# Value products, transposes and normalisations of the first three head groups, one head later

### What does this kernel compute?

```python
h = relu(einsum('btk,ok->bto', windows(x), W) + b)          # 5 frames of 128
h = gamma * (h - running_mean) * rsqrt(running_var + EPS) + beta

n = layernorm(h)
q, k, v = split(n @ attn_W + attn_b)                         # 16 heads of 16
scores = where(causal, k @ q.T / 4, -10000)                  # per head
out = (softmax(scores) applied to v).reshape(b, n, d) @ out_W + out_b
h = h + out

xf = layernorm(h)
probs = softmax(xf @ gate_w.T)
top_w, top_idx = top_k(probs, 4)                             # top_w normalised
h = h + sum_e combine[:, e] * expert_e(xf) + shared(xf)      # silu(x w1) * (x w3) @ w2
```

### What does the change do?

In the loop over heads, TensorE issues the products of groups 0, 1 and 2 at heads 5, 9 and 13 (before: 4, 8 and 12), and the transposes of their copies at heads 6, 10 and 14 (before: 5, 9 and 13). ScalarE's copies and VectorE's normalisations move along. In the list WORK the logits of the gate (`lg`) now come ahead of group 0's transpose (`onorm`, 0), as they do in the new order on TensorE. The last group stays after the loop. No instruction is added or left out.

```diff
 WORK = (...
-         ("conv", 2, "F"), ("onorm", 0, "E"), ("lg", 0, "R")] + [("n1t", t, "F") for t in range(NT)]
+         ("conv", 2, "F"), ("lg", 0, "R"), ("onorm", 0, "E")] + [("n1t", t, "F") for t in range(NT)]
...
-                    if X and h == 5:
+                    if X and h == 6:
                         transpose_raw(0)
...
-                    if X and h == 9:
+                    if X and h == 10:
                         transpose_raw(1)
...
-                    if X and h in (4, 8, 12):
+                    if X and h in (5, 9, 13):
                         weigh_values(h // 4 - 1)
-                    if X and h == 13:
+                    if X and h == 14:
                         transpose_raw(2)
...
-                    if X and h in (4, 8, 12):
+                    if X and h in (5, 9, 13):
                         copy_raw(h // 4 - 1)
...
-                    if X and h == 5:
+                    if X and h == 6:
                         normalise(0)
-                    if X and h == 9:
+                    if X and h == 10:
                         normalise(1)
...
-                    if X and h == 13:
+                    if X and h == 14:
                         normalise(2)
```

### What did one profiled run look like?

How to read it: one execution, slowest core, us unless ns; L and a number is a source line. 1 busy time by engine, 2 the same in 40 slices (tenths; PEclk the granted TensorE clock), 3 DMA queues, 4 the chain that set the end, 5 groups by cost and what they waited for, 6 DMA issues and landing times.

```text
span 710.7 us, 14796 instructions
## 1 busy us (share of the span) xinstructions
PE 590.7 (83%) x4416; PEld 441.9 (62%) x4416; DVE 483.1 (68%) x1712; ACT 335.0 (47%) x837; POOL 414.1 (58%) x643
## 2 busy tenths in 40 slices
PE   5957999998999989889889779998999999999000
PEld 4633655755656656557545458787889999998000
DVE  3456775786776867867867555476766777777495
ACT  1301454463463453543646255457566777776000
POOL 5330354534875956848938365546677666666474
PEclk9867999999999999999999999999999999999555
DMA  5263505717348156265189423335596555552795
GB/s 167 71 145 78 132 13 134 194 46 165 93 106 179 58 123 155 63 144 131 54 173 336 140 92 87 113 93 180 178 299 180 168 162 147 171 169 67 271 412 197
DMA packets 65503, 104.54 MB, mean 147 GB/s; under 512 B 13544, under 2 KB 52407, under 8 KB 65041
## 3 DMA queue, kind: packets, MB, share of 16 engines
q1 hardware_dynamic: 48673, 73.96, 39.0%
q0 software_dynamic: 11840, 24.98, 10.2%
q10 hardware_dynamic: 4912, 4.65, 2.0%
HBM read 60.21 MB, written 44.95 MB: 148 GB/s over the span
## 4 chain that ended last, share of the span: by engine, by line
PE 42%; POOL 14%; DVE 13%; issue 5%; ACT 3%; DMA 1%; ACTq 0%; SPq 0%; POOLq 0%; DVEq 0%
PE ex L838 13%; PE pv L846 7%; PE work L818 4%; POOL expert_rows L1520 4%; PE pv L615 4%; POOL total L1618 3%; PE mx L838 3%; PE work L651 2%; POOL P L1531 2%; DVE nmax L1176 2%; POOL rstd L1553 1%; DVE nmax L1179 1%; POOL hcur L1540 1%; PE work L631 1%; POOL resid L1548 1%
## 5 line engine op out<-in xcount | busy, mean ns | idle before, releaser
L1604 POOL DMA_INDIRECT results<-scaled,place_i x108 | 105.4, 976 | 59.9 <-issue 41.7
L1520 POOL DMA_INDIRECT expert_rows<-n,row_i x96 | 101.8, 1060 | 20.5 <-issue 18.7
L838 PE MATMUL ex<-rowsT,w_now 128*128 128x128 f32 x816 | 108.7, 276 | 3.0 <-ACT rowsT L1021 1.2
L838 PEld LDWEIGHTS ex<-rowsT,w_now 128*128 128x128 f32 x816 | 99.2, 192 | 5.8 <-issue 4.1
L1531 POOL TENSOR_SCALAR_AFFINE_SELECT P<-P 128x256 f32<-128x256 f32 x128 | 52.8, 412 | 63.0 <-ACT P L899 61.7
L1176 DVE TENSOR_REDUCE nmax<-mx 128x1 f32<-128x371 f32 x128 | 68.8, 538 | 21.2 <-PE mx L585 20.4
L846 PE MATMUL pv<-w,hidden 128*128 (+1 forms) x264 | 79.8, 384 | 2.4 <-DVE scaled L1417 1.5
L1021 ACT ACTIVATE rowsT<-work 128x256 f32<-128x256 f32 x132 | 50.6, 384 | 48.0 <-PE work L818 47.5
L897 ACT ACTIVATE P<-ex 128x371 f32<-128x371 f32 x128 | 60.8, 475 | 26.1 <-PE ex L600 24.5
L1038 ACT ACTIVATE w_now<-w 128x512 f32 x108 | 67.4, 624 | 7.2 <-PE ex L838 5.3
L1384 DVE TENSOR_TENSOR hidden<-silu,ex 128x128 f32<-128x128 f32 x108 | 31.1, 288 | 44.7 <-ACT silu L1050 44.6
(11 more groups left out here) (210 smaller groups left out, 1330.4 us busy)
## 6 DMA issues: line engine op xcount, KB each, us to landing
rows<-expert_rows SPq DMA_DIRECT2D x108, 134.5 KB, 2.2
yc<-results SPq DMA_DIRECT2D x24, 512.0 KB, 10.9
qk_scratch<-qkp SPq DMA_DIRECT2D x16, 576.0 KB, 3.9
Qs<-qk_scratch SPq DMA_DIRECT2D x96, 96.0 KB, 3.2
w<-w_in SPq DMA_DIRECT2D x3, 2176.0 KB
Ks<-qk_scratch SPq DMA_DIRECT2D x16, 288.0 KB, 5.0
Ks<-qk_scratch SPq DMA_DIRECT2D x16, 192.0 KB, 5.4
expert_rows<-n SPq DMA_DIRECT2D x24, 128.0 KB, 4.4
```

Source lines behind the costliest of these rows:

```text
L838: mm = pe.matmul(hid_place(j)[:, units], w, rowsT[:, j % 2, 128 * c:128 * (c + 1)], start=(c == 0), stop=(c == KC - 1))
L1520: nc.gpsimd.indirect_dma_start(out=expert_rows, out_offset=bass.IndirectOffsetOnAxis(ap=row_i[0:ROWS[t], n:n + 1], axis=0), in_=n2[0:ROWS[ ...
L1604: nc.gpsimd.indirect_dma_start(out=results, out_offset=bass.IndirectOffsetOnAxis(ap=place_i[:, u:u + 1], axis=0), in_=scaled[:, u, :], in_ ...
```

### How long did it take before?

| | before |
|---|---|
| median of 3 runs | 714.73 us (714.16 to 716.32) |
| profiled execution, its own time | 712.47 us |
| its span | 710.7 us |
| TensorE matmul busy | 590.7 us (83%) |
| VectorE busy | 483.1 us (68%) |
| GpSimd busy | 414.1 us (58%) |
| ScalarE busy | 335.0 us (47%) |
| mean granted TensorE clock | 0.938 of full speed |

### What was predicted before the run?

No engine was taken to bound the attention steps, but a chain of waits changing between GpSimd, TensorE and VectorE. Sum: 714.7 - 2.0 (step 6) - 0.9 (step 7) - 0.5 (steps 0 and 1) = 711.3 us, range 706.5 to 717.

### Faster or slower?

Change in run time: +0.66%.

The kernel became slower: 718.56 us median (717.08 to 721.6, 9 runs) against 714.73 us (711.81 to 716.32, 9 runs of the kernel before beside them). The ratio is 1.0066, 95% interval 1.0046 to 1.0086.

The account below looks back on a forecast made before the run.

Parts of the forecast that it names:

- the net of zero for steps 2 to 5: Two effects nearly cancel: 0.5 to 1.2 us lost at heads 6 to 8 against gains at head 13; taken as zero.
- half a microsecond gained in steps 0 and 1: Steps 0 and 1, which have no sends, were to give perhaps 0.5 us together.
- Step 6: GpSimd's masks and sends set the pace; group 3's product starts near 399.5 in place of 401.45, saving 2.0 us.
- Step 7: Group 2's transpose waits 0.9 us for the route's table; one head later that wait is gone, saving 0.9 us.
- The way to the slower side: Later normalisation costs 1.2 us in each of steps 2 to 5, nothing won at head 13: 717.5 us; slower 0.19.
- Head 13: In steps 2 to 5, VectorE's idle 0.84 us behind the product goes away; positions and last normalisation are less crowded.

### Why was the prediction wrong?

The prediction was 711.3 us, faster; measured were 718.56 us, slower by 0.66%. A step here is one of the stretches of 40 to 60 us in which the engines go through the 16 heads, and group 0, 1 or 2 stands for the values' product of four heads with its transpose and normalisation.

- **The main cause is the move of group 1's product from head 8 to head 9.** Moved alone it took the kernel to 719.23 us, 0.92% above before; with this one move taken back, the rest of the change gave 711.83 us, ratio 0.9989 (0.9960 to 1.0017). At like granted clock (0.936 to 0.939) the whole change took 717.08 to 720.57 us and that kernel 712.6 and 714.12. At head 8 that product of 1.37 us filled the time in which VectorE splits the maxima and takes head 8's. With the product moved, TensorE waits at head 9 and does the product afterwards. When the split was moved along with the product, TensorE's waits for the maxima fell from 20.1 to 16.1 us (before 16.2), the time fell from 719.23 to 715.1 us, and steps 0 and 1 took 37.84 and 48.15 us again (before 37.87 and 48.21). In these two steps the cause is shown both ways; in steps 2 to 5 taking the product back shows that group 1's move costs, and the moved split won back 0.2 us a step at most.
- **The step that failed** is the net of zero for steps 2 to 5, with half a microsecond gained in steps 0 and 1. It looked for what a product waits for, which are masks, and those waits did fall from 3.0 to 0.4 us; it did not ask what waits a product covers at its old place. Steps 0 and 1 lost 1.48 and 0.82 us, steps 3 and 5 at full clock 1.04 and 0.77. Taking group 1 back won 0.69 us in step 0, 0.55 in step 1 and 0.7 to 1.0 in each of steps 2 to 5, 4 to 5 us in all, which is near the 0.77% (5.5 us) between the two ratios.
- **Step 6**, forecast to save 2.0 us, saved 0.62. The chain there did lose its wait for the mask of group 2, but group 1's product came to stand behind the maxima's split at head 9, and group 3's product started 0.68 us earlier in the step and not 2. Alone, group 2's move saved 1.60 us in this step, at the granted clock of before (0.96). Group 0's saved 1.97 with no stretch at half clock, and group 1's lost 1.15 at 0.92. In steps 2 to 5 one stretch at half clock cost 1.4 to 1.7 us, so most of these two figures may be clock. Groups 0 and 2 together saved 0.56. The direction held, and the size of 2.0 us is borne out by no run. The product of 2.66 us that the prediction read there was itself at half clock; at full clock it takes 1.4 us.
- **Step 7**, forecast to save 0.9 us by the wait for the route's table, saved 1.95 in the traces; that wait is gone, another of 0.8 us came in for the bank of the gate's logits. With group 2 alone moved the step saved 1.04. The direction held, and the size did with that move alone.
- **The way to the slower side** that was named, the later normalisation of group 0, gave 717.5 us, near the measured time, for a wrong reason. Group 0 moved alone gave 713.69 us against 713.41, although TensorE then waits for the bank of the gate's logits, 1.5 us in each of steps 2 to 5 and 0.7 in step 1. That normalisation did come to stand behind the third layer norm, as predicted, without the cost that was given to it. With the whole change, copying the logits earlier removed that wait and left the time at 717.5 us, with other waits in its place. By the step lengths (49.67 to 49.68 us, before 49.56 to 49.59), TensorE makes that wait up before the step ends.
- **Head 13** in step 0 also lost what group 2's product had covered at head 12: alone, that move made step 0 0.91 us longer, since TensorE waits for ScalarE's exponentials. In steps 1 and 2 nothing of it was left at the end of the step. VectorE's idle 0.84 us there did shrink to 0.16 in step 5, as forecast, and won nothing that the step lengths show.

Open remains why group 1's move costs 0.7 to 1.0 us in steps 2 to 5 beside the other two moves and only 0.25 to 0.4 us by itself, and how much of the 1.85 us behind step 7 belongs to the change: TensorE there waits 0.6 us for rows of an expert and 1.5 in place of 0.9 for copied weights, in this one trace.

### What carries over to other kernels?

Before a piece of work is moved away from a wait of its own, see what it covers at its old place: in an engine with a fixed order, an independent product is also a filler under another engine's work, and here a product of 1.37 us taken from beside VectorE's split went with a loss of 0.9%, where no product's wait for a mask had been above 0.6 us. Move the parts of a change one by one when they act at different places: of three like moves one was neutral, one gained late and lost early, and one carried the loss. A wait in the list of waits is a cost only if the end of its stage moves with it; measure the stage's length before going after it.

### What was not expected of the hardware?

The granted TensorE clock fell to half (1.2 GHz) in single steps of some executions, and each such step, with a mean of 0.97, took 1.4 to 1.7 us more: 52.03 us against 50.35 and 50.60 with the whole change, 51.52 against 49.83 and 49.97 with group 1 alone, 51.20 against 49.54 with group 2 alone. In the profiled run of before, steps 2 to 5 had none, with the whole change two, with group 2 alone three. With the logits copied earlier two steps had 0.935 and took 2.7 to 2.8 us more (52.92 and 52.87 against 50.14 and 50.13). The median granted clock over all executions was 0.939 for the kernel before (in both sets of experiments), 0.937 with the whole change, 0.935 with group 1 alone, 0.934 with group 2 alone and 0.943 with groups 0 and 2, so near-identical kernels differ in it, and differences of 0.3% in the medians are to be compared at like clock. The runs don't show what sets it off.
